# Fixed tables for the causal layer's groups, with one place for score tiles and three banks in its first half

### What is the reference?

```python
x = x + attn_a(layernorm(x))     # causal attention, 16 heads of 64
x = x + ffn(layernorm(x))        # expert-mixed attention without a mask, 16 heads
x = x + attn_b(layernorm(x))     # retention scan with a gate
x = x + ffn(layernorm(x))

def attn_a(x):                   # the layer that the change touches
    q, k, v = (split_heads(x @ W.T) for W in (Wq, Wk, Wv))
    scores = einsum('bhtc,bhkc->bhtk', q, k) * 64 ** -0.5
    attn = softmax(where(causal, scores, -inf))
    return einsum('bhtk,bhkc->bhtc', attn, v) merged over heads @ Wo.T
```

### What does the change do?

In the causal layer the credit is replaced by two fixed tables, `a_first` and `a_second`, keyed by pair and cycle; an entry comes behind the cycle's first score tile, and, new, with `behind` also after the PV step. In the first half all score tiles use one place (`one`, `lag = 1`: a score product waits for the exponential just before it), and the two banks of the other place go to the groups, which take banks 7, 2 and 3 in turn. The queries of the second pair move from the dense stretch in front into the first pair. The denominators' step and the emptying of the value banks move to where the expert layers have them.

```diff
-    def attention(L, h, jobs, table=None):
-        P.banks, P.turn = [7], 0
+    def attention(L, h, table):
+        one = L == "a" and h == 0
+        P.banks, P.turn = [7, 2, 3] if one else [7], 0
...
+                c.one = one
+                c.lag = 1 if one or (L == "a" and not cyc) else 2
...
         for k, c in enumerate(cyc):
             P.step("E", c)
...
             P.step("S", c, 0)
...
-            fill(k)
-            if any(e[1] <= k for e in queue):
-                overdue(k)
+            if len(pend) == 2:
+                close(cyc[k - 2])
+            others((c.g.p, c.tk))
             if len(c.tiles) == 2:
                 P.step("S", c, 1)
             if k > 0:
                 P.step("PV", cyc[k - 1])
                 pend.append(cyc[k - 1])
-                if room(k + 1) < 0:
-                    fill(k)
-                if len(pend) == 2:
-                    close(cyc[k - 1])
+                if cyc[k - 1].last:
+                    emptied(cyc[k - 1])
+            others((c.g.p, (c.tk, "values")))
             P.advance()
...
+    def at_tk(table, q, tk, *items):
+        row = table.setdefault((q, tk), [])
+        for it in items:
+            row.append(("grp",) + it if isinstance(it[0], Grp) else it)
+
+    def behind(table, q, tk, *items):
+        at_tk(table, q, (tk, "values"), *items)
+
+    def weights(x, i):
+        return [("wl", "a", x) + divmod(i, NP)] if i < 2 * NP else []
...
+    def a_first():
+        tb = {}
+        tb[0, 0] = weights("K", 3)
+        for q in range(NP):
+            (hk, pk), (hq, pq) = divmod(q + 2, NP), divmod(q + 1, NP)
+            q0, q1 = (Grp("Q", "a", (hq, pq, cl), ND, 1.0) for cl in range(2))
+            k0, k1 = (Grp("K", "a", (pk, 2 * hk + i), ND, 1.0) for i in range(2))
+            v0, v1 = (Grp("V", "a", (8 + q, j), ND, 1.0) for j in range(2))
+            at_tk(tb, q, 0, (q0, 0, 6))
+            behind(tb, q, 0, (q0, 6, ND), (q1, 0, 4))
+            at_tk(tb, q, 1, (norm_group("NK", "a", (pq, hq)), 0, 2))
+            behind(tb, q, 1, (q1, 4, ND))
+            if q == 0:
+                at_tk(tb, q, 2, (Grp("T", "x", (8,), ND, 0.35), 0, ND), ("norm", 10))
+            at_tk(tb, q, 2, (v0, 0, 5))
+            t = 9 + q
+            if t < NT:
+                behind(tb, q, 2, (Grp("T", "x", (t,), ND, 0.35), 0, ND))
+                if t + 2 < NT:
+                    behind(tb, q, 2, ("norm", t + 2))
+            behind(tb, q, 2, (v0, 5, ND))
+            at_tk(tb, q, 3, *weights("Q", q + 3))
+            behind(tb, q, 3, (v1, 0, 6))
+            at_tk(tb, q, 4, (v1, 6, ND), (norm_group("NQ", "a", (hq, pq)), 0, 2), (k0, 0, 3))
+            at_tk(tb, q, 5, (k0, 3, ND))
+            at_tk(tb, q, 6, (k1, 0, 6))
+            at_tk(tb, q, 7, (k1, 6, ND))
+            if q < NP - 1:
+                tb[q + 1, 0] = weights("K", q + 4)
+        return tb
+
+    def a_second():
+        tb = {}
+        tb[0, 0] = weights("K", 11)
+        tb[0, 7] = [("xl", "a", x) for x in range(3)]
+        tb[7, 0] = [("f_pre", "f1")]
+        for q in range(NP):
+            if q < NP - 1:
+                entry(tb, q, 0, Grp("Q", "a", (1, q + 1, 0), ND, 1.0), True)
+                entry(tb, q, 2, norm_group("NK", "a", (q + 1, 1)))
+                entry(tb, q, 3, Grp("Q", "a", (1, q + 1, 1), ND, 1.0), True)
+                at_tk(tb, q, 4, *weights("Q", q + 11))
+                entry(tb, q, 10, norm_group("NQ", "a", (1, q + 1)))
+            if q > 0:
+                entry(tb, q, 5, Grp("T", "a", (q - 1,), ND, 0.35))
+            if q < NP - 2:
+                for i in range(2):
+                    entry(tb, q, 6 + 2 * i, Grp("K", "a", (q + 2, 2 + i), ND, 1.0), True)
+            if q < NP - 1:
+                entry(tb, q, 12, Grp("O", "a", (q, 0), ND, 1.0), True)
+                entry(tb, q, 14, Grp("O", "a", (q, 1), ND, 1.0), True)
...
-    second = kq_items("a", 0, 1, (0, 1))
-    items += second[:4] + [kq["NK", 0, 0], kq["NQ", 0, 0]] + second[4:]
+    items += weights("K", 2) + weights("Q", 2) + [Grp("K", "a", (1, ch), ND, 1.0) for ch in range(2)]
+    items += [kq["NK", 0, 0], kq["NQ", 0, 0]]
...
-    attention("a", 0, jobs)
+    attention("a", 0, a_first())
...
-    second_half("a", (2, 3))
+    attention("a", 1, a_second())
...
-                        if ti > 2:
-                            t.wait_ge(aEX, ti - 2)
-                        pd = PSD[(ti - 1) % 2]
+                        if ti > c.lag:
+                            t.wait_ge(aEX, ti - c.lag)
+                        pd = PSD[0 if c.one else (ti - 1) % 2]
```

More of the change, by code:

```diff
@@ L56, in __init__ @@
         self.pv = self.dn = None
+        self.one = False
+        self.lag = 2
 class Att:
@@ L446, in close @@
                 P.step("bw", c.g.p, c.pv)
-            if table is None:
-                emptied(c)
             P.step("gd", c)
@@ L451, in close, with others @@
             for i in range(18):
-                P.delay(2 + i * (c.g.n - (3 if table is None else 4)) // 18, "gn", "gn", c.g, i)
+                P.delay(2 + i * (c.g.n - 3) // 18, "gn", "gn", c.g, i)
+        def others(key):
+            for it in table.get(key, ()):
+                if it[0] == "grp":
+                    P.atoms(*it[1:])
+                else:
+                    P.do(it)
         for k, c in enumerate(cyc):
             P.step("E", c)
[L456 to L461, removed]
             P.step("S", c, 0)
@@ L466, in attention @@
                 P.step("mk", c)
-            if table is not None:
-                if len(pend) == 2:
[L469 to L482, removed]
-            fill(k)
-            if any(e[1] <= k for e in queue):
-                overdue(k)
+            if len(pend) == 2:
+                close(cyc[k - 2])
+            others((c.g.p, c.tk))
             if len(c.tiles) == 2:
@@ L497, in attention @@
         pend.append(cyc[-1])
-        if table is not None:
-            emptied(cyc[-1])
+        emptied(cyc[-1])
         close(cyc[-1])
         P.flush(key="gn")
-        overdue(len(cyc))
-        for st in rest:
-            P.do(st)
     def entry(table, q, tk, grp, halves=False):
@@ new lines, in a_second @@
+    def a_second():
[18 more added lines that the diff above has]
+                entry(tb, q, 14, Grp("O", "a", (q, 1), ND, 1.0), True)
+            else:
+                entry(tb, q, 0, Grp("O", "a", (q, 0), ND, 1.0), True)
+                entry(tb, q, 2, Grp("O", "a", (q, 1), ND, 1.0), True)
+                entry(tb, q, 8, Grp("T", "a", (q,), ND, 0.35))
+            if q < NP - 1:
+                tb.setdefault((q + 1, 0), [])[:0] = weights("K", q + 12)
+        return tb
@@ L612, in build_plan @@
     P.flush(upto=P.tick + 5)
[L613 to L623, removed]
-        x = kq_items("a", 0, p, (0, 1))
-        for t in with_p:
-            x = x[:4] + late[t] + x[4:] if t == with_p[-1] else late[t] + x
-        jobs.append((x, p))
-    jobs.append((late[NT - 1] + kq_items("a", 1, 0, (2, 3)), NP))
-    attention("a", 0, jobs)
+    attention("a", 0, a_first())
     P.flush(upto=P.tick + 5)
     do(("wl", "a", "O", 0, 0))
-    second_half("a", (2, 3))
+    attention("a", 1, a_second())
     P.flush(upto=P.tick + 5)
@@ L710, in ffn @@
         P.flush(upto=P.tick + 5)
-        attention(L, 0, (), f_first(L))
+        attention(L, 0, f_first(L))
         P.flush(upto=P.tick + 5)
-        attention(L, 1, (), f_second(L))
+        attention(L, 1, f_second(L))
         P.flush(upto=P.tick + 5)
@@ L1296, in _ @@
                             s.wait_ge(sDN, o.dn)
-                        pd = PSD[(ti - 1) % 2][:].rearrange("p (a n) -> p a n", a=2)[:, :, q0:CH]
+                        pd = PSD[0 if c.one else (ti - 1) % 2][:].rearrange("p (a n) -> p a n", a=2)[:, :, q0:CH]
                         r = RING[(ti - 1) % NRING].rearrange("p (a n) -> p a n", a=2)[:, :, q0:CH]
```

### Where does the old version spend its time?

One profiled execution on the slowest core, in us unless ns is written; L12 is line 12 of the kernel. 1 busy time (PEld: TensorE's weight loads), 2 busy tenths in 40 slices (PEclk: granted clock), 3 DMA queues, 4 the chain that ended last, 5 costly groups with the idle time before them and its releaser, 6 DMA issues.

```text
span 2407.4 us, 39782 instructions; the slowest of 8 cores (2397.4 to 2407.4 us)
## 1 busy us (share of the span) xinstructions
PE 2148.4 (89%) x13380; PEld 770.2 (32%) x13608; DVE 1295.6 (54%) x2171; ACT 1487.3 (62%) x1509; POOL 639.2 (27%) x766
## 2 busy tenths in 40 slices
PE   4888889998899999989999789998999999899987
PEld 2322222222443333222222234444432332222223
DVE  4367735555653455544554758886444544434444
ACT  1134467876104888989999322333038888899993
POOL 4144434443302221111222313334021221111122
PEclk9999999999899999999999899999899999999999
DMA  7111141312520000012212431116200100111012
GB/s 173 39 28 18 19 97 40 67 54 91 155 88 27 28 27 27 19 53 62 62 36 80 116 94 71 62 59 192 92 18 27 36 27 19 53 45 45 27 62 105
DMA packets 49443, 146.92 MB, mean 61 GB/s; under 512 B 6496, under 2 KB 8672, under 8 KB 48992
## 3 DMA queue, kind: packets, MB, share of 16 engines
q1 hardware_dynamic: 31680, 116.41, 13.9%
q0 software_dynamic: 15552, 27.27, 6.9%
q10 hardware_dynamic: 2016, 0.70, 0.1%
HBM read 138.06 MB, written 33.55 MB: 71 GB/s over the span
## 4 chain that ended last, share of the span: by engine, by line
PE 72%; DVE 10%; issue 8%; ACT 7%; POOL 2%; DMA 1%; ACTq 0%; DVEq 0%; POOLq 0%; SPq 0%
PE psd L1202 15%; PE psx L1221 11%; PE psx L1236 6%; PE psx L1126 6%; PE psx L1122 6%; ACT MISC L1299 6%; PE psd L1117 5%; PE psx L1146 5%; PE psx L1154 3%; PE psx L1117 3%; PE psd L1154 2%; PE psd L1146 2%; DVE MISC L1482 2%; DVE STT L1502 2%; PE psx L1130 1%
## 5 line engine op out<-in xcount | busy, mean ns | idle before, releaser
L1299 ACT ACTIVATE MISC<-psd,NEGC 128x1024 bf16<-128x1024 f32 (+3 forms) x1152 | 1188.6, 1088 | 398.2 <-PE psd L1204 391.3
L1202 PE MATMUL psd<-MISC,KT 64*128 64x512 bf16 (+3 forms) x1344 | 506.1, 377 | 60.8 <-ACT MISC L1299 34.4
L1204 PE MATMUL psd<-MISC,KT 64*128 64x512 bf16 (+3 forms) x1344 | 511.6, 381 | 0.0
L1221 PE MATMUL psx<-MISC,VT 128*64 128x512 bf16 (+3 forms) x1152 | 372.3, 387 | 16.1 <-POOL MISC L1692 10.5
L1223 PE MATMUL psx<-MISC,VT 128*64 128x512 bf16 (+3 forms) x1152 | 373.1, 387 | 0.0
L1202 PEld LDWEIGHTS psd<-MISC,KT 64*128 64x128 bf16 x1344 | 124.2, 92 | 583.3 <-issue 574.4
L1299 ACT ACTIVATE RING<-psd,NEGC 128x1024 bf16<-128x1024 f32 (+3 forms) x192 | 206.0, 1073 | 127.4 <-PE psd L1204 126.6
L1685 POOL TENSOR_TENSOR MISC<-MISC 128x512 bf16<-128x512 bf16 x96 | 104.9, 1093 | 441.3 <-DVE MISC L1396 398.9
L1685 POOL TENSOR_TENSOR MISC<-KT 128x512 bf16<-128x512 bf16 x96 | 103.7, 1080 | 436.1 <-DVE KT L1389 380.6
L1236 PE MATMUL psx<-MISC,ONESs 128*32 128x512 bf16 (+2 forms) x2304 | 211.3, 379 | 0.0
L1482 DVE COPY MISC<-MISC 32x512 f32<-32x512 f32 x384 | 196.7, 512 | 12.1
(11 more groups left out here) (207 smaller groups left out, 3086.1 us busy)
## 6 DMA issues: line engine op xcount, KB each, us to landing
XB<-Xs SPq DMA_DIRECT2D x40, 512.0 KB, 3.9
MISC<-fWq SPq DMA_DIRECT2D x32, 512.0 KB, 3.5
Xs<-XA SPq DMA_DIRECT2D x24, 512.0 KB, 3.1
Xs<-XB SPq DMA_DIRECT2D x24, 512.0 KB, 2.6
XB<-xin SPq DMA_DIRECT2D x16, 512.0 KB, 6.1
XA<-xin SPq DMA_DIRECT2D x16, 512.0 KB, 4.6
MISC<-fWk SPq DMA_DIRECT2D x16, 512.0 KB, 3.5
y<-XB SPq DMA_DIRECT2D x16, 512.0 KB, 2.7
```

The source lines that it names most:

```text
L1202: mm(pd[:, s:CH], ks[0:64, :], q[0:64, cl * CH + s:(cl + 1) * CH], start=True, stop=True, tile_position=(0, 0))
L1204: mm(pd[:, CH + s:2 * CH], ks[64:128, :], q[64:128, cl * CH + s:(cl + 1) * CH], start=True, stop=True, tile_position=(64, 0)).then_inc(sSC, 1)
L1221: mm(PVB[cl][0:64, s:CH], va[:, 0:64], r[:, s:CH], start=(c.tk == 0), stop=lastk, tile_position=(0, 0))
L1299: s_.activation(r, pd, AF.Exp, bias=NEGC[:, col:col + 1], scale=sc).then_inc(aEX, 1)
```

### What were the times without the change?

| | |
|---|---|
| time, median of 3 runs | 2409.67 us (2408.6 to 2530.38) |
| profiled execution | 2409.2 us |
| its span, slowest core | 2407.4 us (2397.4 to 2407.4 us over the cores) |
| TensorE busy | 2148.4 us, 89% |
| VectorE busy | 1295.6 us, 54% |
| ScalarE busy | 1487.3 us, 62% |
| GpSimd busy | 639.2 us, 27% |
| chain that ended last | TensorE 72%, VectorE 10%, issue 8%, ScalarE 7% |

### Did it help?

Run time went down by 1.5%.

With the change the kernel took 2372.15 us (median of 4 runs, 2370.82 to 2374.11), beside 2409.14 us before: a ratio of 0.9849, with a 95% interval of 0.983 to 0.9868, or 37 us less. The profiled execution took 2374.11 us; its slowest core has a span of 2372.5 us.

The account below looks back on a forecast made before the run. TensorE was taken to bound the layer in both halves, with waits and a lowered clock in the first. Terms of 20 + 8 - 4 + 4 = 28 us took 2409.7 to about 2382 us, range 2354 to 2412 us.

Parts of the forecast that it names:

- Two thirds of the waits for evictions go, 20 us: Causal layer's first half: three banks in turn and an early transpose remove two thirds of TensorE's waits on VectorE, 20 us.
- Half of the clock's loss comes back, 8 us: Causal layer's first half: a clock of 0.91 over 180 us costs 16 us, of which half, 8 us, returns.
- the drop follows the waits: First half: the clock falls behind waits; eight matmuls took 3.27 us after a 3.10 us wait, otherwise 1.90 us.
- The single score place costs 4 us: First half: score products wait for the 1.11 us exponential just before, mostly hidden by six matmuls; 4 us taken off.
- The rival that I named: First half's one score place: 96 tiles, each 0.4 us of exponential uncovered, cost 38 us, leaving 2420 us; no separate chance given.
- The three terms: First half: 20 us from waits, 8 us from the clock, less 4 us for the single score place.
- VectorE is next and caps the gain: First half: no more to be had, since VectorE, 12.8 and 14.8 of 20 us busy, is next and its work stays.
- The moved queries cost the same elsewhere: Queries moved from the dense stretch into the first pair: same cost there, so no term in the sum.
- The second half gives 4 us, since its waits stay: Causal layer's second half: TensorE at 36.6 of 40 us, full clock; mask and exponential waits stay, so 4 us gained.

### Why was the prediction right, and which term it missed?

**The measured outcome and its main cause.** The kernel got 37 us faster (2409.14 to 2372.15 us), all of it in the causal layer. On one core the first half gave 25.0 us, the dense stretch ahead of it 10.0 us and the second half 5.9 us, and what lies behind took 3.5 us more (over all cores, by the median, nothing is lost there). The main cause is the first half's, and that is two things that work only together: three banks for the groups take away the waits for evictions, and slices of groups on both sides of each score product hide the exponential that the single score place exposes. The four combinations show it, as time of the first half on that core:

| | one bank, two places | three banks, one place |
|---|---|---|
| groups placed by credit | 211.2 us (before) | 210.3 us |
| groups placed by the table | 240.0 us | 185.9 us (186.2 us as changed) |

By the median over the 8 cores the four are 208.0, 210.5, 242.9 and 185.7 us. The table's row holds some 8 us more work than the credit's (an estimate: 36 more matmuls, and 32 of this size took 7.07 us), so it understates what the table gains with three banks. For the whole kernel the ratios to the kernel before are 0.9997 with the banks alone, 1.0094 with the table alone and 0.9849 with both. A second, smaller part is where the second pair's queries stand: with them back in the dense stretch the kernel took 12.6 us more by the median of all core spans.

Banks alone gave nothing: waits for VectorE fell from 32.0 to 3.0 us, and waits for exponentials rose from 3.0 to 30.5 us. The table alone cost 29 us, about 8 of them for that work. With both, waits for VectorE are 3.7 us and those for exponentials 4.9 us. When only the slices behind the products with the values were set ahead of them again, the waits for exponentials were back at 33.5 us and the half took 203.5 us.

**"Two thirds of the waits for evictions go, 20 us."** Right, and somewhat too small. TensorE's idle time in the first half fell by 23.4 us (41.0 to 17.6 us); the waits that name VectorE fell by 28.3 us, and those for masks and squares rose by 3 us. The Trainium skill, Perfetto Trace Analysis, section Matmuls under Optimizing Tensor Performance, says that independent groups should rotate through PSUM banks so that the evacuation of one overlaps the next. The runs agree for the table (261.1 us with one bank, 185.9 us with three, one score place in both). With the groups placed by credit the three banks gave nothing (211.2 to 210.3 us), since they were taken from the scores and the waits for exponentials rose by 27.5 us.

**"Half of the clock's loss comes back, 8 us."** Right. The granted clock went from 0.91 to 0.99 (over the cores, from 0.91 to 0.95 before to 0.98 to 1.00 after), and busy time fell by 1.6 us with 36 more matmuls in it, some 8 us at full clock: together about 10 us. The reading behind it, that the drop follows the waits, was too coarse. With the slices set ahead of the products with the values, TensorE idled 39.3 us of 203.5 and kept a clock of 1.00; its longest wait was 2.1 us. The kernel before idled 41.0 us of 211.2 with waits up to 4.2 us, at 0.91. The Trainium skill, TensorE: Matmul & The Clock Gate, section on psum-queue depth-cycling, describes a kernel in which frequent short idling between matmul groups made the clock swing between its two levels. The kernel before may be such a case (0.91); the run with 32 waits of about a microsecond isn't (1.00).

**"The single score place costs 4 us."** Right for this table with three banks, as far as the waits tell: those for exponentials rose from 3.0 to 4.9 us. No run has this table with three banks and two score places. With the table and one bank the single place cost 21.1 us (19.1 us by the median over the cores), 8.1 of them waits for exponentials and most of the rest clock. The rival that I named, 38 us of exposed exponential, was not fanciful: with three banks and the groups still placed by credit it came to 30.5 us, and it was avoided by where the slices stand, not by how many matmuls there are. I had judged this from the six matmuls ahead of the second tile only; the four behind the PV step matter as much.

**Luck in the first half's sum.** The three terms came to 24 us and the half gave 25.0 us, which looks exact. But 23.4 us of idle time and about 10 us of clock came back, some 33 us, and about 8 us of work went in that the forecast's sum does not have. The hit of the half as a whole is two terms that were too small and one that was missing.

**"VectorE is next and caps the gain."** Wrong, without harm. It was busy 138.4 of 186.2 us after the change (74%) and held TensorE for 3.7 us. With three banks its queue of reciprocals and copies no longer decides when a group may start.

**"The moved queries cost the same elsewhere."** This is the step that failed, and it is the largest part of why the forecast fell 9 us short: the dense stretch, put at nothing, gave 10.0 us. Set back in front with their norms, they made the dense stretch 7.9 us and the first half 2.6 us longer (91.3 and 188.8 us beside 83.4 and 186.2 us), and the median of all core spans 2378.0 us instead of 2365.4 us. In front, they are work on the path, and their norms wait 3.2 us for GpSimd's squares; in the first pair they fill time that is otherwise lost to exponentials (4.2 us) and to a clock of 0.80. The same 20 matmuls (4.4 us at full clock) are charged in one place and more than free in the other.

**"The second half gives 4 us, since its waits stay."** The size was near (5.9 us), the reason was not. Most of it is work that left: the half has 16 key matmuls fewer (weight loads of keys 112 to 96), about 3.5 us at full clock, and its busy time fell by 4.4 us while its idle time fell by only 1.5 us. Nor were its waits mainly for masks and exponentials, as the forecast read them: before, those for VectorE were the largest (13.7 us, beside 9.6 for exponentials and 6.9 for masks). They rose to 20.4 us, while those for masks fell to 1.2 us and for exponentials to 6.1 us. The kernels that had the table took 287.1 to 287.9 us in all, beside 293.3 us before and 295.4 us with the old placement in the second half and new banks in the first. What the other entries of the table do was not tried one by one.

### What carries over to other kernels?

Before giving PSUM banks from one user to another, find what the giver's spare place hid, and put work of that length exactly there: in the first half, banks and placement were worth about 0 and -29 us apart and +25 us together. Count the matmuls of each stage before and after as well: a table that moves work across a stage's edge makes one stage look better and the other worse than it is. A single undo can mislead here, so change one resource and one order separately, and read waits by releaser as well as the time: a run that is as fast as before can have exchanged all its waits. Work that must be done anyway is cheapest where TensorE would otherwise wait; ask of each moved group what it stood behind in the old place and what it fills in the new one.

### What did the runs show of the hardware that I had not expected?

The cost of idle time depends on how it is cut, and not on that alone. 39.3 us of idle time with 32 waits of about 1 us each left the clock at 1.00 on this core (0.99 to 1.00 on all). With the table and one bank, where no core waited longer than 2.8 us at once, the clock over the half was 0.92 to 0.93 with one score place, but anywhere from 0.93 to 0.99 with two: cores 5 and 7 ran the same 1057 matmuls with nearly the same waits for VectorE (64.0 and 62.9 us), one at 0.99 and the other at 0.93, so that TensorE was busy for 175.6 us on one and 187.2 us on the other. A difference in clock seen on one core is therefore not yet an effect of the change; all eight have to be read. What decides between these cases the runs don't show.
